# Attention between two quantised feed-forwards on eight cores: another layout of the row scratch, inverses of the softmax sums kept in PSUM, and the last head's additions moved to VectorE

## The edit

Each partition's high and low parts lie together in the scratch, so that one head's part is an access of 16 x 2 rows (16 outermost) where it was 2 x 16, or 2 x 2 x 16 for two parts in one load. A head's rows take 6 loads of 32 rows where they took 2 of 64 and 2 of 32. The sums are inverted where they lie, in four pieces of 64 columns in pairs 3 and 4, into the free half of the PSUM bank, and used from there; the copy, the two small transfers and the HBM round trip go. The sums' last products move from pair 3 to pair 2 and the normalisation from pair 7 to pair 4. All ten additions of head 15 and the six low parts are VectorE's, in head 15; TensorE's early output terms take all high parts first.

```diff
+def rows_in_scratch(scratch):
+    rows = scratch.rearrange("g part odd p t -> (g part odd p) t")
+    return rows.rearrange("(g p part odd) t -> g p part odd t", g=2, p=P, part=2)
+
+def load_parts(sp, scratch, h, parts, rows, tokens, loaded):
+    first = h % (H // 2) * (HD // 2)
+    of_head = rows_in_scratch(scratch)[h // (H // 2), first:first + HD // 2]
+    for n, part in enumerate(parts):
+        sp.dma_start(rows[n * HD:(n + 1) * HD, tokens].bitcast(F32), of_head[:, part, :, tokens]).then_inc(loaded, 16)
 def load_k_rows(sp, d, h, k_rows, loaded, tokens=slice(0, SEQ)):
-    k = rows_of_head(d["k"], h, tokens)
-    sp.dma_start(k_rows[0:HD, tokens].bitcast(F32), k[0]).then_inc(loaded, 16)
-    sp.dma_start(k_rows[HD:ROWS, tokens].bitcast(F32), k).then_inc(loaded, 16)
+    load_parts(sp, d["k"], h, K_PARTS, k_rows, tokens, loaded)
...
-            sp.dma_start(rows[0].rearrange("a p t -> p a t"), rh[:, r % 2].bitcast(F32)).then_inc(rh_stored[r % 2], 16)
+            sp.dma_start(rows[:, HI, :, at:at + CHUNK], rh[:, r % 2].bitcast(F32)).then_inc(rh_stored[r % 2], 16)
...
-    TURN_PAIR, SUM_PAIR, INVERT_PAIR = 5, 3, 5
+    TURN_PAIR, SUM_PAIR = 5, 2
+    INVERT_PAIRS, PIECES = (3, 4), 4
...
-    p_o, p_d = banks[:, 6, :], banks[:, 7, :]
+    p_o, p_d = banks[:, 6, :], banks[:, 7, 0:QC]
+    p_inv = banks[:, 7, QC:2 * QC]
...
-    O_LO_PAIRS = range(MAX_PAIR + 1, PAIRS)
+    LOW_PARTS_AT = {3: (0,), 4: (1,), 5: (2,), 6: (3,), 7: (4, 5)}
...
             if h > 0:
-                move_sums(h - 1)
-                store_inverses(h - 1)
+                store(h - 1)
             if h + 1 < H:
                 load_max_rows(h + 1)
-            if h > 0:
-                spread_inverses(h - 1)
-                store(h - 1)
...
-        def invert_sums(h):
-            wait(dve, inv_stored, 16 * h)
-            dve.wait_ge(den_moved, 16 * (h + 1))
-            dve.reciprocal(inv_c[:], den_c[:]).then_inc(inverted, 1)
+        def invert_piece(h, n):
+            cols = slice(n * PIECE, (n + 1) * PIECE)
+            dve.wait_ge(den_done, h + 1)
+            dve.reciprocal(p_inv[:, cols], p_d[:, cols]).then_inc(inverted, 1)
...
                     if slot_of(h, kt):
                         next_maximum(*slot_of(h, kt))
+                    if h > 0 and j in INVERT_PAIRS:
+                        invert_piece(h - 1, kt - 2 * INVERT_PAIRS[0])
                 if j == MAX_PAIR and h + 1 < H:
                     minus_max(h + 1)
-                if j == INVERT_PAIR and h > 0:
-                    invert_sums(h - 1)
-                if h == H - 2 and j in O_LO_PAIRS:
-                    for n in (2 * (j - O_LO_PAIRS[0]), 2 * (j - O_LO_PAIRS[0]) + 1):
+                if j == INVERT_PAIRS[-1] and h > 0:
+                    normalise(h - 1)
+                if h == H - 1:
+                    for kt in (2 * j, 2 * j + 1):
+                        if kt in EVEN[1:] + ODD[1:]:
+                            add_tile(kt)
+                    for n in LOW_PARTS_AT.get(j, ()):
                         low_part(n)
-                if h == H - 1 and 2 * j + 1 in ODD[1:]:
-                    for n in (2 * (j - 1), 2 * (j - 1) + 1):
-                        add_half(n)
-                if j == PAIRS - 1 and h > 0:
-                    normalise(h - 1)
...
-                    if kt == 2 * (SUM_PAIR + 1) and c == 0 and h > 0:
-                        wait(act, den_moved, 16 * (h - 1))
-                        act.wait_ge(den_done, h)
-                        act.activation(den[:], p_d[:, 0:QC], ACT.Copy).then_inc(den_raw, 1)
...
-        for h in range(H):
-            for n, (k, odd) in enumerate(LAST_POOL_ADDS if h == H - 1 else POOL_ADDS):
+        for h in range(H - 1):
+            for n, (k, odd) in enumerate(POOL_ADDS):
```

More of the change, by code:

```diff
@@ L136 @@
 SLOTS = 2 * NQ
-N_LOADS = 4
-def rows_of_head(scratch, h, tokens):
-    return scratch[h // (H // 2), :, :, h % (H // 2) * HD // 2:(h % (H // 2) + 1) * HD // 2, tokens]
+HI, LOW = 0, 1
+Q_PARTS, K_PARTS = (HI, LOW, HI), (HI, HI, LOW)
+N_LOADS = len(Q_PARTS) + len(K_PARTS)
+def rows_in_scratch(scratch):
[6 more added lines that the diff above has]
+        sp.dma_start(rows[n * HD:(n + 1) * HD, tokens].bitcast(F32), of_head[:, part, :, tokens]).then_inc(loaded, 16)
 def load_q_rows(sp, d, h, q_rows, loaded):
-    q = rows_of_head(d["q"], h, slice(0, OWN))
-    sp.dma_start(q_rows[0:2 * HD, :].bitcast(F32), q).then_inc(loaded, 16)
-    sp.dma_start(q_rows[2 * HD:ROWS, :].bitcast(F32), q[0]).then_inc(loaded, 16)
+    load_parts(sp, d["q"], h, Q_PARTS, q_rows, slice(0, OWN), loaded)
 def load_k_rows(sp, d, h, k_rows, loaded, tokens=slice(0, SEQ)):
-    k = rows_of_head(d["k"], h, tokens)
-    sp.dma_start(k_rows[0:HD, tokens].bitcast(F32), k[0]).then_inc(loaded, 16)
-    sp.dma_start(k_rows[HD:ROWS, tokens].bitcast(F32), k).then_inc(loaded, 16)
+    load_parts(sp, d["k"], h, K_PARTS, k_rows, tokens, loaded)
 def load_rows(sp, d, h, q_rows, k_rows, loaded):
@@ L314, in store_rotated @@
             j, at = g % TPC, g // TPC * CHUNK
-            rows = (d["q"] if j < 2 else d["k"])[j % 2, :, :, :, at:at + CHUNK]
+            rows = rows_in_scratch(d["q"] if j < 2 else d["k"])[j % 2]
             sp.wait_ge(rope_hi, r + 1)
-            sp.dma_start(rows[0].rearrange("a p t -> p a t"), rh[:, r % 2].bitcast(F32)).then_inc(rh_stored[r % 2], 16)
+            sp.dma_start(rows[:, HI, :, at:at + CHUNK], rh[:, r % 2].bitcast(F32)).then_inc(rh_stored[r % 2], 16)
             sp.wait_ge(rope_lo, r + 1)
-            sp.dma_start(rows[1].rearrange("a p t -> p a t"), rr[:, r % 2]).then_inc(rl_stored[r % 2], 16)
+            sp.dma_start(rows[:, LOW, :, at:at + CHUNK], rr[:, r % 2]).then_inc(rl_stored[r % 2], 16)
         def stored(rotations):
@@ L643, in attention @@
     POOL_ADDS = sorted([(k, 0) for k in EVEN[1:]] + [(k, 1) for k in ODD[1:]])
-    LAST_POOL_ADDS = [(k, 0) for k in EVEN[1:]]
     AHEAD = 6
     MAX_PAIR = (NT - AHEAD) // 2 - 1
-    TURN_PAIR, SUM_PAIR, INVERT_PAIR = 5, 3, 5
+    TURN_PAIR, SUM_PAIR = 5, 2
+    INVERT_PAIRS, PIECES = (3, 4), 4
+    PIECE = QC // PIECES
     rows = list(first_rows) + [(T(f"q_rows{u}", [P, OWN], F32R)[:], T(f"k_rows{u}", [P, SEQ], F32R)[:])
@@ L657, in attention @@
     o_raw = T("o_raw", [P, 2, QC], F32)
[L658 to L661, removed]
+    rden_last = T("one_over_sum_of_last_head", [P, QC], F32)
     o_out = T("o_out", [P, QC], F32)
     p_a, p_b = banks[:, 0:4, :].rearrange("p (b c) q -> p b c q", b=2), banks[:, 4:6, :]
-    p_o, p_d = banks[:, 6, :], banks[:, 7, :]
+    p_o, p_d = banks[:, 6, :], banks[:, 7, 0:QC]
+    p_inv = banks[:, 7, QC:2 * QC]
     wo_hi_done, wo_split = S("wo_hi_done"), S("wo_split")
@@ L674, in attention @@
     added, added_dve = S("pool_added"), S("dve_added")
-    den_done, den_raw, den_moved = S("sum_done"), S("sum_copied"), S("sum_columns_loaded")
-    inverted, inv_stored, inv_loaded = S("sum_inverted"), S("one_over_sum_stored"), S("one_over_sum_loaded")
+    den_done, inverted = S("sum_done"), S("sum_piece_inverted")
     o_raw_done, o_norm, o_stored = S("o_raw_done"), S("o_normalised"), S("o_stored")
@@ L685, in attention @@
     O_HI_STEPS = range(2, 2 + len(O_PIECES))
-    O_LO_PAIRS = range(MAX_PAIR + 1, PAIRS)
-    EARLY_TERMS = [(g, i) for g in range(EARLY_BANKS) for i in range(3 * (KC - 1))]
-    BESIDE = 4 * 3 * (KC - 1)
+    LOW_PARTS_AT = {3: (0,), 4: (1,), 5: (2,), 6: (3,), 7: (4, 5)}
+    HI_TERMS, LOW_TERMS = range(2 * (KC - 1)), range(2 * (KC - 1), 3 * (KC - 1))
+    EARLY_TERMS = [(g, i) for terms in (HI_TERMS, LOW_TERMS) for g in range(4) for i in terms]
+    BESIDE = len(EARLY_TERMS)
+    EARLY_TERMS += [(g, i) for g in range(4, EARLY_BANKS) for i in (*HI_TERMS, *LOW_TERMS)]
     FIRST_TERM_PAIR = 2
@@ L697, in last_block, with adds_until @@
         return o[0:LAST_ROWS, KC - 1, half * CHUNK:(half + 1) * CHUNK]
[L699 to L708, removed]
+    def adds_until(k):
+        return max(k - 1, 1 + (k in ODD))
     def slot_of(h, kt):
@@ L722, in load_max_rows @@
                 sp.dma_start(qa[h % U][ROWS + n:ROWS + n + 1, :].bitcast(F32), m[:].bitcast(F32)).then_inc(m_row, 16)
[L724 to L740, removed]
         def store(h):
@@ L791, in split_minus_max, with add_tile @@
             dve.tensor_tensor(m_lo[:], p_d[0:NQ, 0:P], m_hi[:], ALU.subtract).then_inc(m_split, 1)
[L793 to L797, removed]
+        def add_tile(k):
+            tiles, dst = EVEN if k in EVEN else ODD, acc[:, (H - 1) % 2, k % 2]
+            fresh = k == tiles[1]
+            if k == EVEN[1]:
                 dve.wait_ge(den_done, H - 2)
[L799 to L803, removed]
+            if not fresh:
+                dve.wait_ge(added_dve, adds_until(k) - 2)
+            dve.wait_ge(exp_done, 2 * (NT * (H - 1) + k + 1))
+            first = ex[:, tiles[0] % RING, :] if fresh else dst
+            dve.tensor_tensor(dst, first, ex[:, k % RING, :], ALU.add).then_inc(added_dve, 1)
         def low_part(n):
```

(31 more changed lines are left out.)

## The program it belongs to

```python
x = x + 0.5 * ffn(layernorm(x))          # int8-quantised 512x512 product, scale, bias
x = x + attention(layernorm(x))          # 16 heads of 32, rotary q and k, softmax over all 2048 keys, Wo
x = x + 0.5 * ffn(layernorm(x))
# x: (4, 2048, 512) float32; softmax(q k^T / sqrt(32)) v per head
```

## Baseline

| what | value |
|---|---|
| median of 3 runs | 769.97 us |
| profiled execution, its own time | 771.71 us |
| its span (slowest core, core 1) | 770.2 us |
| spans of the 8 cores | 757.6 to 770.2 us |
| TensorE busy | 677.3 us, 88% |
| GpSimd / VectorE / ScalarE busy | 524.2 / 510.9 / 378.8 us |
| maxima on VectorE (128x1024 from PSUM) | 1216 ns each, x240 |
| additions on GpSimd (128x1024) | 2382 ns each |
| reciprocal on VectorE, 128x256 from PSUM / 128x8 from SBUF | 1757 / 203 ns |
| row loads of one head | 4 issues, 1.13 MB |
| `wo_raw` load, 1 MB, issued right behind head 1's row loads | 22.6 us to landing |
| DMA share and rate, 0 to 20 us (inputs) | 0.84 of 16 engines, 250 GB/s |
| DMA share and rate, 180 to 220 us (row loads) | 0.35, 98 GB/s |
| DMA share and rate, 300 to 600 us | 0.14 to 0.15, 48 to 49 GB/s |

### Profiler output for the unedited kernel

The page is one execution under the profiler, slowest core; times in us unless marked ns, Lnnn a source line. Parts: engine busy times, 40 slices in busy tenths (PEclk is TensorE's granted clock), DMA queues, the critical chain, the costliest instruction groups (busy, mean ns, idle before and its releaser), DMA issues. The chain is left out here.

```text
span 770.2 us, 15526 instructions; the slowest of 8 cores (757.6 to 770.2 us)
## 1 busy us (share of the span) xinstructions
PE 677.3 (88%) x4712; PEld 404.3 (52%) x4712; DVE 510.9 (66%) x702; ACT 378.8 (49%) x707; POOL 524.2 (68%) x269
## 2 busy tenths in 40 slices
PE   1599998889398999999999999999999999979874
PEld 0267776667155545555455555455554555436541
DVE  4997888748465556766666665666666667855475
ACT  2752342200145556556556565565565656736243
POOL 2975678628187659679596695786975957935245
PEclk9999999999669899999999999999999999979985
DMA  8800244545131101111111111111110100000002
GB/s 247 274 3 29 98 143 156 160 155 148 47 105 46 52 26 63 54 39 63 29 52 63 33 57 55 37 62 39 49 62 27 60 15 15 3 15 10 6 29 83
DMA packets 28429, 52.18 MB, mean 68 GB/s; under 512 B 6878, under 2 KB 11614, under 8 KB 26910
## 3 DMA queue, kind: packets, MB, share of 16 engines
q1 hardware_dynamic: 28350, 51.19, 20.2%
HBM read 33.76 MB, written 14.74 MB: 63 GB/s over the span
## 5 line engine op out<-in xcount | busy, mean ns | idle before, releaser
L882 ACT ACTIVATE p_exponentials<-banks 128x512 f32<-128x512 f32 x512 | 278.4, 596 | 173.0 <-PE banks L931 172.3
L176 DVE TENSOR_REDUCE maxima<-banks 128x1 f32<-128x1024 f32 x240 | 281.5, 1216 | 120.7 <-PE banks L165 120.6
L908 POOL TENSOR_TENSOR p_exp_sums<-p_exp_sums,p_exponentials 128x1024 f32<-128x1024 f32 x124 | 291.0, 2382 | 5.5 <-ACT p_exponentials L882 5.5
L908 POOL TENSOR_TENSOR p_exp_sums<-p_exponentials 128x1024 f32<-128x1024 f32 x31 | 73.3, 2381 | 120.2 <-ACT p_exponentials L882 120.2
L939 PE MATMUL banks<-p_exponentials,v 128*32 128x256 f32 x2048 | 150.2, 401 | 0.0
L931 PE MATMUL banks<-rows_of_head 98*128 98x512 f32 x256 | 100.8, 455 | 3.5 <-DMA rows_of_head<-p_minus_max_lo 3.1
L931 PE MATMUL banks<-p_q_rows,p_k_rows 98*128 98x512 f32 x256 | 97.3, 442 | 2.9 <-ACT p_exponentials L882 2.8
L939 PEld LDWEIGHTS banks<-p_exponentials,v 128*32 128x32 f32 x2048 | 55.2, 112 | 60.1 <-issue 39.6
L165 PE MATMUL banks<-p_k_rows,p_q_rows 96*128 96x512 f32 x256 | 73.0, 404 | 8.6 <-DVE maxima L176 8.6
L165 PE MATMUL banks<-rows_of_head 96*128 96x512 f32 x224 | 68.1, 422 | 7.9 <-DVE maxima L176 7.9
L931 PEld LDWEIGHTS banks<-rows_of_head 98*128 98x128 f32 x256 | 45.4, 196 | 51.3 <-issue 45.7
(11 more groups left out here) (130 smaller groups left out, 805.8 us busy)
## 6 DMA issues: line engine op xcount, KB each, us to landing
scratch_k<-p_rotated_hi SPq DMA_DIRECT2D x8, 512.0 KB, 3.2
scratch_k<-p_rotated_then_lo SPq DMA_DIRECT2D x8, 512.0 KB, 3.9
p_k_rows<-scratch_k SPq DMA_DIRECT2D x8, 512.0 KB
rows_of_head<-scratch_k SPq DMA_DIRECT2D x7, 512.0 KB
p_cos_sin_cos<-in_rope SPq DMA_DIRECT2D x4, 768.0 KB, 10.1
rows_of_head<-scratch_k SPq DMA_DIRECT2D x9, 256.0 KB
x<-in_x SPq DMA_DIRECT2D x8, 256.0 KB, 11.6
x_other_half<-in_x SPq DMA_DIRECT2D x8, 256.0 KB, 9.4
```

The source lines that it names most:

```text
L176: dve.tensor_reduce(mx[:, h % 2, r // 2, r % 2:r % 2 + 1], scores, AX.XY, ALU.max).then_inc(used, 1)
L882: act.activation(ex[:, kt % RING, c * 512:(c + 1) * 512], p_b[:, c, :], ACT.Exp, scale=SCALE).then_inc(exp_done, 1)
L908: pool.tensor_tensor(dst, first, ex[:, k % RING, :], ALU.add).then_inc(added, 1)
```

## Measured

Change in run time: -6.5%.

The kernel after takes 719.86 us (median), the kernel before 769.8 us: a ratio of 0.9349, 95% interval 0.9309 to 0.9389. The profiled execution took 719.37 us with a span of 717.5 us on its slowest core (before: 771.71 and 770.2). Its cores lie within 714.6 to 717.5 us, where before they spread over 757.6 to 770.2 us. One of the four runs of the kernel after took 768.51 us, with the four cores of one die at a lower granted clock (0.83 to 0.86), and the ratio leaves it out.

What follows compares the result with a forecast made beforehand. The prediction took TensorE, 95 to 97% busy in attention except at three stalls, as the bound. Gains of 9.5 + 5 + 6 + 7 + 2 + 5, about 34 us, gave 736 us, range 724 to 750.

Steps and rivals of the forecast that it cites:

- few outermost entries as few engines: Row loads, 98 GB/s on 0.35 of the DMA engines: two outermost entries keep few engines at work; 16 should be quicker.
- The heads in full swing: Heads between the first and last: TensorE's 15.5 us wait for maxima goes, less a smaller new wait; about 5 us net.
- a wait that the new reciprocals would make: Between the maxima: four reciprocals of 64 columns, about 0.55 us each, make a smaller wait of their own.
- Full clock behind the barrier between the first two phases: Behind the barrier stall, clock 0.50 for 17 us: full clock returns about 5 us, if a 2 us gap leaves it up.
- The barrier and the first head's loads: Barrier: 1 MB load lands sooner, about 9.5 us of 11.61 us idle gone; first head's quicker loads give perhaps 2 us.
- Head 1's maximum rows: Head 1's start: the 3.09 us wait behind row loads and the 0.76 mean clock after it, together about 6 us.
- The end of head 14: Low parts beside GpSimd's additions delay the maxima split, TensorE waits 3.97 us; moved to head 15, about 7 us gained.
- the end after head 15 stays: After head 15: the end of the kernel stays as before, with no gain counted.
- The way to the other side: Reciprocals hold up both maxima buffers 2 us more in each of 15 heads, loads stay slow: about 790 us; slower given 0.02.

## Afterwards

### Why the prediction was right in its direction and too small

The main cause of the 50 us is the number of outermost entries of the row loads, the transfers that bring each head's rows of q and k back from HBM. With the new layout and its loads of 16 outermost entries alone in the kernel before, the time was 724.18 us, 46 us of the 50. With everything of the change but two outermost entries in each load, it was 824.34 us. At two entries about 2 of the 16 DMA engines work (a share of 0.13), at sixteen 15 to 16 (0.96 to 0.99), and one queue carries the row loads and the small transfers that each head needs. The prediction read few outermost entries as few engines, and that was right. The 0.35 and 98 GB/s that it took for the row loads hold the 1 MB of `wo_raw`, the raw output weights, as well; in one head's loads of the kernel before the share was 0.13 to 0.29.

- **The heads in full swing: the step that failed.** The forecast took the 15.5 us that TensorE was seen waiting for maxima buffers, took off about 10 us for a wait that the new reciprocals would make, and kept about 5 us. Measured: 28.8 us. Head for head, 30.84 us became 28.42 us. Two sizes in this term were wrong. First, the wait was counted only as idle time. Over twelve heads of the kernel before TensorE's products also took 13.5 us longer, 11.6 us of it in six heads in which the clock fell at the wait (0.95 on average over the head, 0.76 to 0.78 over the 7 to 8 us from the wait on). Secondly, the four reciprocals of a head cost nothing. They take 551 ns each, as estimated, but a head without them (28.44 us, with the layout alone) is as long as one with them, and TensorE never waits for a maxima buffer: VectorE falls behind in the two pairs (steps of two key tiles) that hold them and has caught up two pairs later.
- **What this gain was put down to.** The prediction gave it to the sums of the softmax, which no longer move through SBUF and HBM. The wait was read rightly: VectorE stands still in a head's pair 5 until the moved sums land, and TensorE after it. But the same gain comes with the sums still moving, as soon as the row loads ahead of them on the queue are quick. In one head of the kernel before, 4 KB of sums issued at 420.30 us, behind row loads issued from 409.27 us on, let VectorE go on only at 428.47 us; with the layout alone VectorE did not wait for them. With the layout and with the last head's additions and low parts moved to VectorE, but the sums still moving, the time was 719.16 us; with the inverses in PSUM on top it was 719.86 us, which is no difference.
- **Full clock behind the barrier between the first two phases: forecast 5 us, measured none.** The condition was named, that a 2 us gap leaves the clock up. The gap became 2.09 us, and the clock was 0.51 for the 17.0 us behind it, as it had been 0.50 for 17 us behind a gap of 11.61 us. Ahead of the 2.09 us stand two more waits of TensorE, of 1.15 and 0.43 us, so what such a gap alone would do is not shown.
- **The barrier and the first head's loads: forecast 9.5 + 2 us, measured 13.2 us.** `wo_raw` landed in 7.4 us, not 22.6, and the gap fell by 9.5 us. The 3.7 us ahead of it belong to head 0's row loads: before, TensorE waited 2.19 us for them and then had a clock of 0.83 from 162 to 172 us, and both are gone.
- **Head 1's maximum rows, the small transfer that its scores wait for: forecast 6 us, measured 6.4 us.** The wait of 3.09 us and the half clock behind it both went.
- **The end of head 14, where VectorE's low parts of the finished outputs held up the split of head 15's maxima: forecast 7 us, measured 7.1 us.** Of this 1.5 us came back as a wait in head 15, where TensorE's terms with the low parts now wait for VectorE. That the end after head 15 stays was nearly right. Another 1.1 us was lost after the last head's output began; the clock there was 0.69 where it had been 0.74, and its cause stays open.

The term of the heads came out 23.8 us larger than forecast. The 5 us of clock that did not come and the 2.8 us lost after head 14 hid a part of that, by luck and not by the working, or the time would have lain still further below the range.

The way to the other side, reciprocals that hold up the maxima while the loads stay slow, did not come. Its 790 us is also not what its terms give: 2 us in each of 15 heads on 770 us are 800 us, or 793 us with the 7 us of head 14 taken off. With inverses in PSUM and loads of two outermost entries the kernel was indeed slower than before, but by another wait: the maximum rows of heads 1 to 13 land late behind the row loads (46.1 us of TensorE's waits in all), and a lower clock follows (0.90 to 0.95 over six whole heads).

### What to carry to other kernels

Count the outermost entries of every transfer on both sides, and read the DMA share against them: a share of 0.13 with work queued is two engines of sixteen, and here the small transfers behind such loads came late for TensorE. Price a wait of TensorE by the length of the period it belongs to, compared with a period without it, rather than by its idle time: here 15.6 us of idle time in twelve heads went with 13.5 us of longer products. When two parts of a change remove the same wait, try each alone; here the layout was enough.

### What the runs showed of the hardware

A low part on VectorE, 128x512 with two operands in SBUF, takes 0.67 us as a rule. In head 14 of the kernel before one took 11.1 us. With the layout alone the same happened: the first low part ran from 619.47 us on for 11.1 us and so ended at 630.6 us, just after GpSimd's eight additions in a row had ended at 630.06 us:

```profile
611.38 18.68 POOL L915 TENSOR_TENSOR p_exp_sums<-p_exp_sums,p_exponentials 128x1024 f32<-128x1024 f32 x8
```

The line of the low parts (count, then ns min/median/max), in the kernel before and, with GpSimd idle, in the kernel after:

```profile
L807 DVE TENSOR_TENSOR attention_out_T_lo<-attention_out_T,attention_out_T_hi x6: 669/673/11124, 667.8 to 681.8; 128x512 fp32r<-128x512 f32 x6
```

```profile
L785 DVE TENSOR_TENSOR attention_out_T_lo<-attention_out_T,attention_out_T_hi x6: 681/684/685, 645.6 to 654.6; 128x512 fp32r<-128x512 f32 x6
```

So the operation is not slowed in proportion here; it is held until GpSimd's row of additions has ended. The normalisation shows the same on a smaller scale. With both operands in SBUF it took 1.32 and 1.78 us in two heads with the layout alone, and each time it ended 0.3 us after a row of GpSimd's additions (at 402.55 and 430.99 us). With the inverse in PSUM it took 0.42 us in each head of the kernel after. The Trainium skill, page "GPSIMD Engine Reference", section "Specifications", names VectorE instructions with two SBUF inputs among those that contend with GpSimd for the SBUF interfaces. The traces agree (11.1 us and 0.42 us).

The length of a short wait did not decide whether TensorE's clock fell. In each of the twelve heads of the kernel before TensorE waited twice in a row for a maxima buffer, the second time 0.43 us. The first wait was 0.73 to 1.39 us long in the six heads in which the clock fell behind it, and 0.51 to 1.16 us in the six in which it stayed at 1.00.
